# Down projection in seven block products in a part of its own, with first-part work moved

**Profiler page.** The page is one execution under the profiler, slowest core; times in us unless marked ns, Lnnn a source line. Parts: engine busy times, 40 slices in busy tenths (PEclk is TensorE's granted clock), DMA queues, the critical chain, the costliest instruction groups (busy, mean ns, idle before and its releaser), DMA issues.

```text
span 2557.1 us, 40348 instructions; the slowest of 8 cores (2535.4 to 2557.1 us)
## 1 busy us (share of the span) xinstructions
PE 2486.0 (97%) x14336; PEld 1151.6 (45%) x14336; DVE 1409.2 (55%) x1764; ACT 777.8 (30%) x938; POOL 842.8 (33%) x739
## 2 busy tenths in 40 slices
PE   6999999999879999999999999999999999999998
PEld 2454444445434444444444444444444444444443
DVE  1366677766546526734762664466266536735752
ACT  0344444444433213312331331233133223313321
POOL 2056666766541141122114112311412132132110
PEclk9999999999989999999999999999999999999999
DMA  9377888878686624453462445345344534443412
GB/s 180 72 189 212 227 234 216 214 232 219 223 197 187 171 99 154 159 140 126 159 166 110 149 152 148 125 155 164 114 145 148 161 119 145 161 128 136 161 69 88
DMA packets 154916, 406.35 MB, mean 159 GB/s; under 512 B 76000, under 2 KB 77024, under 8 KB 139104
## 3 DMA queue, kind: packets, MB, share of 16 engines
q10 hardware_dynamic: 46080, 226.51, 24.8%
q1 hardware_dynamic: 94272, 119.06, 15.6%
q0 software_dynamic: 14368, 58.20, 11.8%
HBM read 317.23 MB, written 105.91 MB: 165 GB/s over the span
## 4 chain that ended last, share of the span: by engine, by line
PE 91%; DMA 5%; DVE 2%; issue 1%; POOL 1%; ACT 0%; DVEq 0%; ACTq 0%; POOLq 0%
PE unit L561 45%; PE unit L635 26%; PE unit L450 7%; PE unit L520 6%; PE unit L463 4%; DMA y_scr<-y 3%; DMA wqkv_bf<-wqkv 1%; PE unit L507 1%; DMA y1b_scr<-y1b 1%; PE unit L438 1%; DVE y L720 1%; PE unit L487 1%; DVE bst L725 0%; PE unit L473 0%; POOL y_sums_b L266 0%
## 5 line engine op out<-in xcount | busy, mean ns | idle before, releaser
L635 PE MATMUL unit<-wd_bf,h 128*128 128x512 bf16 x3072 | 664.3, 379 | 0.0
L561 PE MATMUL unit<-y_sums_b,wb 128*128 128x512 bf16 x2304 | 514.8, 380 | 11.4 <-DVE cc L762 11.4
L344 POOL TENSOR_TENSOR ca<-ca,cb 128x1024 f32<-128x1024 f32 x96 | 225.2, 2346 | 864.0 <-ACT cb L893 863.2
L635 PEld LDWEIGHTS unit<-wd_bf,h 128*128 128x128 bf16 x3072 | 300.6, 98 | 362.5
L720 DVE TENSOR_TENSOR y<-unit,xr 128x1024 f32<-128x1024 f32 x128 | 156.5, 1222 | 497.7 <-PE unit L635 450.4
L561 PE MATMUL unit<-y_sums_a,wa 128*128 128x512 bf16 x1536 | 364.5, 380 | 4.7 <-DVE cc L767 3.1
L561 PE MATMUL unit<-yraw,wa 128*128 128x512 bf16 x1536 | 363.9, 380 | 0.1
L561 PEld LDWEIGHTS unit<-y_sums_b,wb 128*128 128x128 bf16 x2304 | 225.7, 98 | 284.4 <-issue 13.5
L826 ACT ACTIVATE y<-y,nmr,rstd 128x1024 f32<-128x1024 f32 x128 | 158.8, 1240 | 548.9 <-POOL nmr L286 541.9
L762 DVE TENSOR_TENSOR cc<-unit,ca 128x1024 f32<-128x1024 f32 x96 | 117.6, 1225 | 287.8 <-POOL ca L344 287.8
L279 POOL TENSOR_SCALAR veps<-mv 128x1 f32<-128x1 f32 x128 | 28.4, 222 | 740.6 <-DVE mv L730 740.6
(11 more groups left out here) (60 smaller groups left out, 2170.4 us busy)
## 6 DMA issues: line engine op xcount, KB each, us to landing
wa<-wa_scr ACTq DMA_DIRECT2D x96, 1024.0 KB, 6.0
wb<-wb_scr ACTq DMA_DIRECT2D x96, 768.0 KB, 4.9
xr<-x SPq DMA_DIRECT2D x64, 512.0 KB, 6.6
y_scr<-y ACTq DMA_DIRECT2D x64, 512.0 KB, 7.2
xr<-y_scr SPq DMA_DIRECT2D x64, 512.0 KB, 3.2
out<-y SPq DMA_DIRECT2D x64, 512.0 KB, 2.6
y1b_scr<-y1b ACTq DMA_DIRECT2D x64, 256.0 KB, 5.4
raw<-wgu POOLq DMA_DIRECT2D x12, 1024.0 KB, 12.6
```

Of the source, the lines that this page charges most:

```text
L344: g.tensor_tensor(ca[:, i % 2, :], ca[:, i % 2, :], cb[:, :], ALU.subtract).then_inc(s_t, 1)
L561: mm = t.matmul(bank[:, 512 * gu:512 * (gu + 1)], w[:, 128 * dc:128 * (dc + 1)], y_of[m][:, dc, :], start=begin and dc == 0, stop=dc == 3, ...
L635: mm = t.matmul(down_ps[rt % 4][:, 512 * k:512 * (k + 1)], h[:, hc, 128 * rt:128 * (rt + 1)], wd[:, hc, 512 * k:512 * (k + 1)], start=(hc ...
```

**Starting point.**

| what | value |
|---|---|
| time, median of three runs | 2573.22 us (2575.22, 2573.22, 2557.02) |
| span of the profiled execution, slowest core | 2557.1 us (cores 2535.4 to 2557.1) |
| TensorE matmuls | 2486.0 us busy, 97%, 14,336 instructions |
| VectorE | 1409.2 us, 55% |
| ScalarE | 777.8 us, 30% |
| GpSimd | 842.8 us, 33% |
| chain that ended last | TensorE 91%, DMA 5%, VectorE 2% |
| granted TensorE clock, means of the cores | 0.990 to 0.995 |

**Computes.**

```python
def layer(x, W_qkv, b_qkv, W_out, b_out, w_gate, w_up, w_down):   # x [16, 4096, 1024] f32
    xn = layernorm(x + attention(x))        # 16 heads of 64, no affine terms
    h = silu(xn @ (w_gate / 127).T) * (xn @ (w_up / 127).T)       # hidden 3072, int32 weights
    return layernorm(xn + h @ (w_down / 127).T)

def attention(x):
    q, k, v = split(x @ W_qkv + b_qkv)
    # windows of 256 positions, 128 apart; in each, and for each head:
    s = softmax(q_w.T @ k_w * 64 ** -0.5)   # [64, 64], over the window's positions
    o = s @ v_w.T                           # [64, 256]; windows concatenated, cut to 4096 rows
    return o.reshape(...) @ W_out + b_out
```

**Modification.** The down projection leaves the groups. h of each pair goes to memory; after all 96 pairs, 32 rounds of 256 rows load it again and make the down projection by the same seven-product scheme, 12 matmuls of 512 columns for each product. VectorE makes five sums of h a round; GpSimd makes the sums of the down weights during the last group. GpSimd's sums of gate and up weights leave the first part: there the int32 blocks are only cast from memory to memory, and the sums are made pair by pair in the first group, two by VectorE and three by GpSimd, and stored for the later groups. The transposed rows have two buffers, and their loads and sums for the next group lie within the pairs of the current one. Softmax keeps its steps in PSUM. In the first part the first weight blocks and constants are loaded in another order, the q, k and v tiles come without the empty steps, the y1 tile has four buffers in place of three, and the first M4 lies ahead of the last projections.

```diff
 # GpSimd, first part: was five weight sums a pair and their stores
+            def cast_blocks(p, k):
+                if k == 0:
+                    g.dma_start(w_h.ap()[p, 0:8:4].transpose([1, 0, 2]),
+                                wgu_h.ap()[p, 0:2].transpose([1, 0, 2])).then_inc(s_cast, 16)
...
 # GpSimd, first group (VectorE makes w11+w12 and w11+w22 in the same way)
+            def weight_sums(i):
+                s = i % 2
+                w22, w11, w12, w21 = wa[s][:, 0], wb[s][:, 0], raw[:, s, 0], raw[:, s, 1]
+                g.wait_ge(s_wq[s], 48 * (i // 2 + 1))
+                if i >= 2:
+                    g.wait_ge(s_wst[s], 32 * (i // 2))
+                    g.wait_ge(s_m7, i - 1)
+                g.tensor_tensor(wa[s][:, 3], w21, w22, ALU.add).then_inc(s_wsp, 1)
+                g.tensor_tensor(wb[s][:, 1], w21, w11, ALU.subtract).then_inc(s_wsp, 1)
+                g.tensor_tensor(wb[s][:, 2], w12, w22, ALU.subtract).then_inc(s_wsp, 1)
...
+            for i in range(NPAIR):
+                grp, p = i // NP, i % NP
                 g.wait_ge(s_a, i + 1)
                 g.wait_ge(s_b, i + 1)
                 g.tensor_tensor(ca[:, i % 2, :], ca[:, i % 2, :], cb[:, :], ALU.subtract).then_inc(s_t, 1)
+                if i + 1 < NP:
+                    weight_sums(i + 1)
+                if grp + 1 < NG:
+                    for k in YSUMS_IN.get(p, ()):
+                        next_y_sum(grp + 1, k)
+                else:
...
+                    if p + 1 < 12:
+                        wd_loads(p + 1)
+                    wd_sums(p)
...
+            for r in range(NRP):
...
+                g.tensor_tensor(d, d, db[r % 2][:, :], ALU.subtract).then_inc(s_dt, 1)
...
+                g.tensor_tensor(y22, y22, d, ALU.add).then_inc(s_dt22, 1)
+                g.tensor_tensor(y11, y11, d, ALU.add).then_inc(s_dt11, 1)
 # SyncE
+            def h_store(i):
+                grp, p = i // NP, i % NP
...
+                q.dma_start(hd_h.ap()[4 * grp:4 * grp + 4, :, 2 * p:2 * p + 2, :]
+                            .rearrange("r p a b -> p r (a b)"),
+                            hs[i % 3][:, :, :, :].rearrange("p r a b -> p r (a b)")).then_inc(s_hst[i % 3], 16)
+            def ht_load(r):
...
+                q.dma_start(ht[r % 3][:, :, :], hd_h.ap()[r]).then_inc(s_ht[r % 3], 16)
 # TensorE: down(g, rt), 48 matmuls for 128 rows, becomes, for 256 rows, products 4, 5, 1, 2, 3, 6, 7 of
+            def down(m, r, bank, begin):
+                h = ht[r % 3]
+                for c in range(12):
+                    if m == 4:
+                        a = h[:, 12 + c, 128:256]
+                    elif m == 3:
+                        a = h[:, c, 0:128]
+                    else:
+                        a = hsum[r % 2][:, HSUM[m], c, :]
+                    mm = t.matmul(half(bank, r), a, wdown[m][:, c, :], start=begin and c == 0, stop=c == 11,
+                                  skip_group_check=True)
+                return mm
...
 # VectorE, softmax: was ssub[:, :] <- s3, then Exp of ssub into aexp in SBUF
+                v.tensor_tensor(s3, s3, negmax[:, :].unsqueeze(2).broadcast_to([128, 8, 64]),
                                 ALU.add).then_inc(s_ssub, 1)
...
 # VectorE, last part
+            def h_sums(r):
...
+                v.tensor_tensor(s[:, HSUM[5]], a11, a12, ALU.add).then_inc(s_hsum, 1)
+                v.tensor_tensor(s[:, HSUM[1]], a11, a22, ALU.add).then_inc(s_hsum, 1)
+                v.tensor_tensor(s[:, HSUM[2]], a21, a22, ALU.add).then_inc(s_hsum, 1)
+                v.tensor_tensor(s[:, HSUM[6]], a21, a11, ALU.subtract).then_inc(s_hsum, 1)
+                v.tensor_tensor(s[:, HSUM[7]], a12, a22, ALU.subtract).then_inc(s_hsum, 1)
...
+            for k in range(3):
+                v.wait_ge(s_hst[k], 16 * (NPAIR // 3))
+            h_sums(0)
+            for r in range(NRP):
+                if r:
+                    rest_of(r - 1)
+                if r + 1 < NRP:
+                    h_sums(r + 1)
...
+                v.tensor_tensor(c, half(bank_z, r), res[:, 1, 512:1024], ALU.add).then_inc(s_o1, 1)
...
+                v.tensor_tensor(c, half(bank_v, r), c, ALU.add).then_inc(s_o22, 1)
+                stats2(r, 1)
```

More of the change, by code:

```diff
@@ L28 @@
 NP = 12
+NPAIR = NG * NP
+NRP = NRT // 2
 NSTEP = NGW + 2
@@ L33, with kb @@
 KB = 1024
-QR = 5
+QR = 6
+XR = 3
+YR = 4
+BASE = 16512
+def kb(off):
+    return BASE + off * KB
 def tile_of(gw):
     return gw + gw // NW
[L43 to L54, removed]
+A_WQKV, A_X, A_V, A_WOUT, A_QK, A_BQK, A_ATTN, A_SOFT, A_BO, A_XR, A_Y1, A_Y1B = (
+    0, 48, 64, 88, 104, 128, 136, 144, 148, 154, 166, 182)
+B_W, B_RAW, B_CA, B_CC, B_CB, B_SG, B_HS, B_WDT = (0, 14), 36, 104, 112, 120, 124, (128, 132, 136), 100
+B_YRAW = (186, 64)
+B_YSUM = ({4: 202, 1: 56, 3: 60, 6: 28, 7: 32}, {4: 80, 1: 84, 3: 88, 6: 92, 7: 96})
+C_W = {1: 40, 3: 52, 2: 140, 4: 152, 5: 164, 6: 176, 7: 188}
+C_HT, C_HSUM, C_YRES, C_YOUT, C_CA, C_CB = (28, 0, 12), (64, 79), (104, 112), (120, 128), (94, 96), (136, 138)
+SMALL = 206
 WA = {4: 0, 5: 1, 1: 2, 2: 3}
 WB = {3: 0, 6: 1, 7: 2}
+S_WA, S_WB, S_RAW = 0, 4, 7
 RING = []
@@ L100 @@
         _use("qk", 2 * qk_tile(_s) + 1)
-    if 1 <= _s <= NGW:
+    if 1 <= _s <= NGW and not o_last(_s):
         _use("o", 2 * (_s - 1))
@@ new lines, in build_program @@
+    veps2 = at("veps2", [128, 4, 1], F32, so + 832)
+    rstd2 = at("rstd2", [128, 4, 1], F32, so + 864)
+    nmean2 = at("nmean2", [128, 4, 1], F32, so + 896)
+    nmr2 = at("nmr2", [128, 4, 1], F32, so + 928)
+    wa = [at(f"wa{k}", [128, 4, 2, 512], BF16, kb(B_W[k])) for k in range(2)]
+    wb = [at(f"wb{k}", [128, 3, 2, 512], BF16, kb(B_W[k] + 8)) for k in range(2)]
+    raw = at("w_blocks", [128, 2, 2, 2, 512], BF16, kb(B_RAW))
+    yraw = [at(f"yraw{k}", [128, 2, 8, 512], BF16, kb(B_YRAW[k])) for k in range(2)]
@@ new lines, in build_program @@
+    ysum = [{m: at(f"y_sum{k}_{m}", [128, 4, 512], BF16, kb(B_YSUM[k][m])) for m in YSUM_ORDER}
+            for k in range(2)]
+    ca = at("ca", [128, 2, D], F32, kb(B_CA))
+    cc = at("cc", [128, 2, D], F32, kb(B_CC))
+    cb = at("cb", [128, D], F32, kb(B_CB))
+    sg21, sg12, sg11, sg22 = (at(f"sg{n}", [128, 512], BF16, kb(B_SG + k))
+                              for k, n in enumerate((21, 12, 11, 22)))
+    hs = [at(f"hs{k}", [128, 4, 2, 256], BF16, kb(B_HS[k])) for k in range(3)]
+    wdt = at("wd_blocks", [128, 2, 2, 512], BF16, kb(B_WDT))
@@ new lines, in build_program @@
+    wdown = {m: at(f"wd{m}", [128, 12, 512], BF16, kb(C_W[m])) for m in range(1, 8)}
+    ht = [at(f"ht{k}", [128, 24, 256], BF16, kb(C_HT[k])) for k in range(3)]
+    hsum = [at(f"hsum{k}", [128, 5, 12, 128], BF16, kb(C_HSUM[k])) for k in range(2)]
+    yres = [at(f"yres{k}", [128, 2, D], F32, kb(C_YRES[k])) for k in range(2)]
+    yout = [at(f"yout{k}", [128, 2, D], F32, kb(C_YOUT[k])) for k in range(2)]
+    da = [at(f"da{k}", [128, 512], F32, kb(C_CA[k])) for k in range(2)]
+    db = [at(f"db{k}", [128, 512], F32, kb(C_CB[k])) for k in range(2)]
@@ L217, in build_program, with y_of, half @@
     ps_t = unit[3][:, 512:1024]
[L218 to L224, removed]
+    bank_x = unit[3]
+    bank_y, bank_z, bank_v = (unit[(len(RING) + k) % 3] for k in range(3))
+    def y_of(m, b):
+        return {2: yraw[b][:, 0, 0:4], 5: yraw[b][:, 1, 4:8]}[m] if m in (2, 5) else ysum[b][m]
+    def half(bank, r):
+        return bank[:, 512 * (r % 2):512 * (r % 2 + 1)]
     def unit_of(kind, i):
         return unit[RING_AT[(kind, i)] % 3]
+    HSUM = {5: 0, 1: 1, 2: 2, 6: 3, 7: 4}
     with nc.Block() as blk:
@@ L254, in sums_store @@
[L254 to L266, removed]
@@ new lines, in y_sum @@
+            def y_sum(b, m, rows):
+                y11, y12, y21, y22 = (yraw[b][:, rh, 4 * kh:4 * kh + 4, rows]
+                                      for kh, rh in ((0, 0), (0, 1), (1, 0), (1, 1)))
+                one, two, op = {4: (y21, y11, ALU.subtract), 1: (y11, y22, ALU.add),
+                                3: (y12, y22, ALU.subtract), 6: (y11, y12, ALU.add),
+                                7: (y21, y22, ALU.add)}[m]
+                return g.tensor_tensor(ysum[b][m][:, :, rows], one, two, op)
@@ L291, in _ @@
                 g.dma_start(wqkv[:, 0, cs, :], wqkv_h.ap()[0, :, cs, :]).then_inc(s_first[part], 16)
-            for b in range(1, 6):
+            for part in range(4):
+                cs = slice(2 * part, 2 * part + 2)
+                g.dma_start(wqkv[:, 1, cs, :], wqkv_h.ap()[1, :, cs, :]).then_inc(s_w1[part], 16)
+            for b in range(2, 6):
                 g.dma_start(wqkv[:, b], wqkv_h.ap()[b]).then_inc(s_w[b], 16)
@@ L308, in _ @@
                         add_bias(2 * i - 2)
[L309 to L319, removed]
+                if 3 <= i < 3 + 2 * NP:
+                    cast_blocks((i - 3) // 2, (i - 3) % 2)
                 if i >= 2 and 2 * i - 1 < NRT:
                     add_bias(2 * i - 1)
-                if i == 2:
-                    raw_load(0)
```

(201 more changed lines are left out.)

558 lines of the change are left out of this document (322 added, 236 removed).

**Estimate beforehand.** TensorE's count of matmuls was taken to bound the kernel: 2573 - 83 + 10 + 8 + 5 - 10 is about 2503 us, or 2487 from the fastest run; predicted 2493 us, range 2450 to 2550.

**After the run.** Change in run time: -2.6%.

The changed kernel takes 2499.14 us (median of five runs, shortest 2498.57) against 2573.22 us; the ratio to the kernel before is 0.9743, 95% interval 0.9708 to 0.9778.

What follows compares the result with a forecast made beforehand.

Steps and rivals of the forecast that it cites:

- the 83 us of the forecast: Down projection: seven products of half blocks replace eight, 2,688 matmuls instead of 3,072; the 384 that go are worth 83 us.
- VectorE keeps up in the last part: Last part: VectorE's work of a round was estimated at 17.4 us, just inside TensorE's 18.1 us.
- The five sums: VectorE, each round of the last part: five sums of 128x1536 at 1.2 ns an element, 9.2 us at most.
- The danger named: Last part: five sums wait for GpSimd, rounds take some 23 us, time about 2650 us; slower by over 1%: 0.08.
- The first group: Gate and up pairs of the first group: VectorE's two-input operations may wait behind GpSimd's three added sums; 10 us lost.
- The loads of the first down blocks in the last group: Last group: the first loads of the down blocks cost about 5 us.
- The seam before the last part: Passage into the last part: draining the stores of h and making the first sum cost 8 us of idle.
- The first part: Start and first pair: the start gains a few microseconds, the first pair's gap shrinks; the sum takes off 10 us.
- The gap at the first pair: First pair: the gap of 11.39 us, which came behind GpSimd, shrinks by about half.
- the sum from the fastest run before: Whole kernel: the same terms counted from the fastest run, 2557 us, give 2487 us.

**Why the prediction was right, and which of its terms were not.**

The prediction said that TensorE's count of matmuls sets the time, and that 384 fewer of them at 0.216 us are worth 83 us, diminished by waits at new places to some 70 to 80 us. The time, 2499.14 us, lies 6 us from the 2493 that it took, and the ratio is 0.9743 (0.9708 to 0.9778).

The main cause is shown: the seven products of the down projection. A round of 256 rows, 84 matmuls, takes 18.13 us, so 32 rounds take 580 us against 663 us for 3,072 plain matmuls: the 83 us of the forecast. With the down projection alone put back to plain matmuls, and all else as changed, a round took 20.7 us and the kernel 2559.2 us, 0.9999 of the kernel before (0.9978 to 1.0019). So the whole measured gain hangs on that one part, and the rest of the change, gains and losses together, comes to nothing.

That VectorE keeps up in the last part was right, by a wider margin than the estimate of 17.4 us in 18.1: it is busy 415 of 570 us there, 13.2 us a round, and TensorE runs 569.4 of the 570 us. The five sums had been set at 1.8 us each, at the rate of f32 additions; four of them take 0.95 us for 1,536 bf16 elements, 0.62 ns an element against 1.2. The Trainium skill, in VectorE: DVE Perf Modes, section What auto-detection actually checks, states that VectorE takes a twofold mode if every tensor is 16-bit with a step of one element, and that a two-source addition reaches this mode and no faster one. The trace agrees: half the time an element of the f32 additions. The danger named, that sums of two SBUF tiles wait for GpSimd and a round takes 23 us, was real for the fifth sum (1.96 us) and too small there to matter.

Four smaller terms, put in by estimate, were mis-sized, and their errors cancelled in part:

- The first group, given 10 us, lost 20: eleven pairs took 153.1 us instead of 133.0. GpSimd's subtraction and three weight sums a pair had been counted (they fit into a pair), but not its row sums for the next group, which came on top in some pairs, nor the length of VectorE's two weight sums, which last until GpSimd's instructions end. Spreading the row sums gave 5.4 us back. Some 7 us stayed in three pairs with VectorE's two additions at 2.83 and 2.61 us, where one takes 0.69 us if GpSimd is idle when it begins. One pair lost 5.7 us behind ScalarE, which made the last normalizations of the first part ahead of the copy that the pair waited for.
- The loads of the first down blocks in the last group, given 5 us, cost 17.6: GpSimd stands 14.96 us waiting for a load ahead of the subtraction that TensorE needs, and TensorE idles 12.00 us in one place and 2.65 in another. With the sums of the down weights made one pair after their loads the last group lost 6.8 us. That kernel, which also spread the row sums of the first group, took 2480.34 us, 0.9689 of the kernel before (0.9672 to 0.9705).
- The seam before the last part, given 8 us, took 11.2: 6.5 us of idle and the rest matmuls at a lower clock behind it (granted clock 0.50, the lower of its two levels, from 1906 to 1912 us behind 4.36 us of idle; 12 matmuls in 4.44 us instead of 2.75 behind 2.11 us).
- The first part, given 10 us of gain, gained 24. The gap at the first pair did not halve (11.39 to 9.72 us): three weight sums and a sum of rows, 689.20 to 699.90 us on GpSimd, now stand ahead of its subtraction. The start gained 4 us, an idle of 3.15 us behind the first pair went, and the steady steps gained some 14 us that had not been looked for. Three y1 buffers, additions of the old size on GpSimd, both together, and softmax in SBUF on top were put back; none brought the 14 us back beyond the scatter (shortest runs 2497.40 to 2498.83 us against 2498.57), though in one profile with the first two back the steady steps took 5.9 us longer. So the cause of these 14 us is open. On the quickest core of the kernel before, the steady steps took 10 us less than on the slowest, with 0.6 instead of 6.9 us of waits for late residual additions; one step without q and k products to cover its softmax cost 4.4 us on the slowest core and 1.6 on the quickest. Neither the order of the tiles nor the transfers that went were tried by themselves.

So 10 + 13 + 3 us too little loss stand against 14 us too little gain. The 12 us that are left are the distance from 2487 us, the sum from the fastest run before, to the 2499 measured. The total was near the mark because its largest term, 83 us, was measured in the trace, and not because each step held; that the errors of the smaller terms half cancelled was luck.

**What to carry to other kernels.**

Where TensorE runs without gaps at a constant price a matmul, removing an eighth of a stage's matmuls is worth that eighth, so long as the sums it needs fit into the other engines' time of the same stage; count that time a round, and count a VectorE addition with both inputs in SBUF at the length of the GpSimd instruction that it may meet. Work that is moved out of one stage must be added up in the one that receives it, with all that is already there on the same in-order engine: here three weight sums, two row sums and a subtraction in a pair. A load and its consumer on one in-order engine want at least one stage between them: here everything behind the consumer waited for the transfer, and one pair of distance took 10.8 of the 17.6 us away.

**What the runs showed of the hardware.**

A VectorE addition with both inputs in SBUF lasted, beside GpSimd, until just after GpSimd's instruction ended: a 128x1024 bf16 sum took 0.69 us begun with GpSimd idle and 2.83 begun beside it, and two such sums in a row each ended 0.55 us behind a GpSimd instruction. That looks like a wait, and not like an addition at a slower rate. The scaling of softmax took 2.43 us with both inputs in SBUF and 0.69 with one of them in PSUM. GpSimd is held up in turn: its 128x1024 sum takes 2.12 us alone and 2.57 beside VectorE's sums. The Trainium skill, in SBUF — State Buffer, section Who interferes with whom, states that a VectorE instruction with two SBUF inputs contends with a GpSimd instruction that reads SBUF; the traces agree, with these numbers. The cost is not fixed: with three y1 buffers and 60 additions on GpSimd in the first part again, at the old places, the scaling from SBUF took 1.12 us and not 2.43.
